# Where the g rows of looped tiles come from, and when the residual is read back, in a fused scan and expert kernel

## The chip, the cores and the metric

The kernel runs on one core of a Trainium2 chip. The metric is the device time of one execution in microseconds, the median of several runs. The engines of the core are named as the profile names them: PE is TensorE (PEld its weight loads), DVE is VectorE, ACT is ScalarE, POOL is GpSimd, SP is SyncE, which here issues DMAs. Each engine takes its own instructions in the order in which the program lists them; they meet only at semaphores.

## The reference, cut to what matters

The input is normalised once (`xn`). The result is `x` plus two branches on `xn`: a selective state-space scan and a mixture of experts.

```
def _L0_attn_ref(x, ...):                      # the scan branch
    xn = (x - mu) / sqrt(var + 1e-05) * norm_w + norm_b
    delta, B_ssm, C_ssm = split(xn @ x_proj_w.T, [R, R + N])
    delta = softplus(delta @ dt_proj_w.T + dt_proj_b)
    A = -exp(A_log)
    C_used = C_ssm[:, arange(L) % 64, :]
    def step(h, (dt, b, xt, c)):
        dA = exp(dt[:, :, None] * A)
        h = dA * h + dt[:, :, None] * b[:, None, :] * xt[:, :, None]
        return h, einsum('bdn,bn->bd', h, c)
    y = scan(step, ...)
    return (y + x * D_param) @ out_proj_w.T

def _L0_ffn_ref(x, ...):                       # the experts: 6 of 64 for each token
    shared = relu2(x @ w_up_shared) @ w_down_shared
    route_w = _route(x, gate_w, gate_bias)
    h = einsum('th,ehi->tei', x, w1_experts)
    a = relu2(h) * route_w[:, :, None]
    return shared + einsum('tei,eih->th', a, w2_experts)

x = x + _L0_attn_ref(xn, ...) + _L0_ffn_ref(xn, ...)
```

There are 2 sequences of 1024 tokens, 256 channels (D) and 64 states (N).

## The kernel before

**Tiles.** A tile of the scan is 2 channels x 64 states on the 128 partitions and the 1024 tokens of one sequence along the row. There are 256 tiles, 32 in each of 8 blocks (`it` counts blocks, `s` tiles of a block, `i = it * 32 + s` all tiles). Every engine has a `body(it, ...)` that walks the steps `s` in the same order, so "step i" means the part of an engine's program that belongs to tile i; how far the engines stand apart is set by semaphores.

**One tile.** For tile c, PE spreads dt over the partitions into PSUM (`bcast_dt`, two matmuls of `spread`, L1349, in step c-2, once scan c-2 is done, as there are two such PSUM tiles). ACT turns it into the decay `exp(dt * A)` in place (`decay`, L843, in step c-2). The input term is g x B, with g = dt x xn. DVE runs the scan itself (L1172), which waits for the product and then for the decay. PE contracts eight finished tiles with C in the next group of eight steps (`y_rows`, L1338; in the loop in the steps whose number is 1, 3 and 5 mod 8, `YPART`).

**Where g x B is made.** In tiles 0 to 31 and from 231 on (`LATE`), and in every fourth tile between (`i % 4 == 3`), PE spreads g into PSUM banks 4 and 5 and DVE multiplies it (`product`, L1149 or L1154). The other 150 tiles are POOL's (L678, in step c-4). POOL does not read PSUM, so its g rows are brought to SBUF in one of two ways:

- by DMA (`load_g`, L465, issued by SP in step c-8): two DMAs copy a row of `g_d` in DRAM to 64 partitions each, into one of four places (`gslot`, NGS = 4). In the kernel before: even tiles.
- through ScalarE (`bcast_ga`, L1372, on PE and the copy L895 on ACT): PE spreads half k of the row (512 tokens) into PSUM bank 5, ACT copies it to `GS`, which has two places. There is one bank, so a spread waits until the copy before it is done (`g_copied`). In the kernel before: tiles with `i % 4 == 1`, half 0 in step i-8, half 1 in step i-6 (`copy_step`).

PE's order in a step is: the dt spreads; a half g spread for DVE's tiles; **in odd steps the spreads of `copies`**; for the experts the second layer (L1451), the first layer (L1408) and the transposes (L1416); the y rows; **in even steps the spreads of `copies`**. ACT's order in a step is: the decay; for the experts the output copy (L913), relu (L883), square (L887) and the copy XT (L890); then the GS copies (L895).

**The experts.** In blocks 1 to 6, every second step is a slot of a pair of expert tiles (128 tokens each); 80 pairs pass through, one slot in 14 is left empty (`PAIR_SLOT`). In one even step PE transposes the newest pair, runs the first layer of the one before and the second layer of the one before that. For each pair SP loads two experts' weights (`load_weights`, L519, 2 x 256 KB), the tokens (`load_inputs`, L509) and stores the outputs (L593), with three buffers. The first three pairs are loaded in step 36, behind a wait for POOL's scatter of the tokens (L543).

**Queues.** SP issues nearly all DMAs, in program order: in each step a piece of the residual if one is due (`again_piece`, L538), the loads of dt and g parts (`load_sub`, L457, every fourth step), `load_g`, the stores of y (L531) and, in odd steps, the experts' DMAs.

**The residual.** After the shared expert, ACT leaves `shared + D * x` in X, and SP stores it to `xs_d` (L537), since X becomes the four places of `gslot`. It is read back into XN in 16 pieces of 128 KB (L540): piece k in tile `AGAIN + AGAIN_STEP * k`, which is 70, 78, ... 190. DVE waits for all 16 ahead of the first of its row sums (`combine`, L1189), in tile 226. From tile 216 on POOL also gathers the experts' rows (L702).

Of the kernel before, what the change touches and what calls it, by code (L numbers as in the profile page):

```python
# [22 lines left out]
N = 64  # L23
# [12 lines left out]
SL = NBATCH * PAIRS  # L36
GRP = 8
PRE = 1
NPRE = PRE * SL
LATE = (BLK - 1) * SL + 7  # L40
# [14 lines left out]
NPK = 4  # L55
NGS = 4
GSLEAD = 8
YPART = {1: (0, 6), 3: (6, 11), 5: (11, 16)}
YSPREAD = {0: (0, 2), 1: (2, 5), 2: (5, 7), 3: (7, 9), 4: (9, 12), 5: (12, 14), 6: (14, 16)}
assert LATE == (BLK - 1) * SL + GSLEAD - 1 and NMT >= (T * TOPK + EXPERTS * (P - 1)) // P  # L60
PARTS = 3
ROWS = PARTS * 2 * SUB
RING = 18
AGAIN, AGAIN_STEP = 2 * SL + 6, 8


def state_space_and_experts(nc, x, xprojT, dtT, vecs, A_l, outT, gateT, gbias, w_up, w_down, w_exp, out):
# [5 lines left out]
    with ctx:  # L73
# [31 lines left out]
        GS = sb("GS", [P, 2, L])  # L105
# [126 lines left out]
        u_pool = sem("u_pool")  # L232
# [47 lines left out]
        def vector_tile(i):  # L280
            return i < NPRE or i >= LATE or i % 4 == 3

        def on_gpsimd(it, c):
            return not vector_tile(it * SL + c) if isinstance(it, int) else c % 4 != 3

        def by_gpsimd(it, c):

            if isinstance(it, int):
                return sum(not vector_tile(i) for i in range(it * SL + c))
            return (it - PRE) * (SL // 4 * 3) + c // 4 * 3 + min(c % 4, 3)  # L290
# [7 lines left out]
        def by_dma(it, c):  # L298

            if isinstance(it, int):  # L300
                return sum(not vector_tile(i) and i % 2 == 0 for i in range(it * SL + c))
            return (it - PRE) * (SL // 2) + (c + 1) // 2

        def by_act(it, c):

            if isinstance(it, int):
                return sum(not vector_tile(i) and i % 4 == 1 for i in range(it * SL + c))
            return (it - PRE) * (SL // 4) + (c + 2) // 4

        def dma_slot(c):  # L310
            return c // 2 % NGS

        def act_slot(c):
            return c // 4 % 2

        def g_rows_dma(it, c):
            return on_gpsimd(it, c) and c % 2 == 0

        def g_copy_act(it, c):
            return on_gpsimd(it, c) and c % 4 == 1  # L320

        def two_g(it, c):

# [8 lines left out]

        def copy_step(i, k):

            return {(NPRE + 1, 0): 28, (NPRE + 1, 1): 29, (NPRE + 5, 0): 30}.get((i, k), i - 8 + 2 * k)

        def copies(it, s):

            n = it * SL + s if isinstance(it, int) else 3 * SL + s
            return [(k, i - n + s) for i in range(n, n + 10) for k in range(2)  # L340
                    if NPRE <= i < LATE and i % 4 == 1 and copy_step(i, k) == n]

        def spread_out(it):

# [76 lines left out]
        def _(sp):  # L421
# [39 lines left out]
            def load_g(block_no, c):  # L461

                b, pair = c // PAIRS % NBATCH, c % PAIRS
                for d2 in (1, 0):
                    sp.dma_start(gslot[dma_slot(c)][d2 * N:(d2 + 1) * N, :],  # L465
                                 g_d[bass.ds(block_no * CH + 2 * pair + d2, 1), b, :].broadcast_to((N, L)))\
                        .then_inc(s_gs[dma_slot(c)], 16)

            def store_parts(q, kind, split, first, second):
                h, b = q // 2, q % 2  # L470
# [62 lines left out]
            def body(it, moe):  # L533
                for s in range(SL):
                    if it == 0 and s == 20:
                        sp.wait_ge(sh_copied, TT)
                        sp.dma_start(xs_d.rearrange("(k p) d -> p k d", p=P), X[:, :, :]).then_inc(xs_stored, 16)  # L537
                    if again_piece(it, s) is not None:  # L538
                        k = again_piece(it, s)
                        sp.dma_start(XN[:, k, :], xs_d[k * P:(k + 1) * P, :]).then_inc(x_again, 16)  # L540
                    if it == PRE and s == 2 * FIRST - 4:

                        sp.wait_ge(scattered, 16 * TT * TOPK)  # L543
                        for p in range(MBUF):
                            load_inputs(p)
                            load_weights(experts_of(p), p)
                    if s % PAIRS == 0:

                        if not beyond(it, s + PAIRS):
                            sp.wait_ge(scan_done, it * SL + s)  # L550
                            load_rates(it + s // PAIRS, 1 - s // PAIRS)
                    if s % SUB == 0:
                        q = s // SUB + NPK - 1
                        if not beyond(it, q * SUB):
                            sp.wait_ge(dt_bcast, it * SL + (q - NPK + 1) * SUB + 1)
                            load_sub(it + q // (SL // SUB), q % (SL // SUB))
                    c = s + GSLEAD
                    if not beyond(it, c) and g_rows_dma(it, c):
                        n = by_gpsimd(it, c - 2 * NGS)
                        sp.wait_ge(xs_stored, 16)  # L560
                        if not isinstance(n, int) or it * SL + c - 2 * NGS >= NPRE:
                            sp.wait_ge(u_pool, n + 3)
                        load_g(it + c // SL, c % SL)
                    if s % GRP == GRP - 1:
                        F = it * 4 + s // GRP - 1
                        if not (isinstance(F, int) and F < 0):
                            ps_, pblk = ((s - GRP), it) if s >= GRP else (s - GRP + SL, it - 1)
                            store_group(F, pblk, ps_)
                    if it == BLK - 1 and s == 2 * GRP - 1:

                        sp.wait_ge(u_pool, by_gpsimd(BLK, 0) + 2)
                        for par in range(2):
                            sp.wait_ge(s_ys[par], 32 * ((BLK - 1) * 2))
                        sp.dma_start(yT[:, 0, :, :], ys_d[0:P, :, :]).then_inc(s_y[0], 16)
                        sp.dma_start(yT[0:P - CH, 1, :, :], ys_d[P:D - CH, :, :]).then_inc(s_y[1], 16)
                    if it == BLK - 1 and s == 26:

                        for par in range(2):
                            sp.wait_ge(s_ys[par], 32 * (BLK * 2 - 1))
                        sp.dma_start(yT[P - CH:, 1, 0, :], ys_d[D - CH:D, 0, :]).then_inc(s_y[2], 16)  # L580
                    if moe and s % 2 == 1:
                        n = (it - PRE) * (SL // 2) + s // 2
                        done, taken = pair_in(n - 2), pair_in(n)
                        if done is not None and done + MBUF < NPAIR:
                            es = experts_of(done + MBUF)
                            sp.wait_ge(moe_L2, done + 2)
                            load_weights(es, done + MBUF)
                        if taken is not None and taken + MBUF < NPAIR:
                            sp.wait_ge(moe_T, taken + 1)
                            load_inputs(taken + MBUF)  # L590
                        if done is not None:
                            sp.wait_ge(moe_out, done + 3)
                            sp.dma_start(yg_d[done * 2 * P:(done + 1) * 2 * P, :].rearrange("(u p) d -> p u d", p=P),  # L593
                                         YO[:, done % MBUF, :, :]).then_inc(s_mo[done % MBUF], 16)
# [25 lines left out]
        def _(pool):  # L620
# [46 lines left out]
            def body(it):  # L667
                for s in range(SL):
                    c = s + GLEAD
                    if not beyond(it, c) and on_gpsimd(it, c):  # L670
                        rows = gslot[dma_slot(c)] if g_rows_dma(it, c) else GS[:, act_slot(c), :]
                        if g_rows_dma(it, c):
                            pool.wait_ge(s_gs[dma_slot(c)], (by_dma(it, c) - dma_slot(c)) * 32 // NGS + 32)
                        else:
                            pool.wait_ge(g_copied, 2 * by_act(it, c) + 2)
                        pool.wait_ge(scan_done, it * SL + c - 3)
                        b = c // PAIRS % NBATCH
                        nc.gpsimd.tensor_tensor(U[:, c % 4, :], rows, B2[:, b * L:(b + 1) * L],  # L678
                                                ALU.mult).then_inc(u_pool, 1)
# [51 lines left out]
        def _(act):  # L731
# [137 lines left out]
            def body(it, moe):  # L869
                for s in range(SL):  # L870
# [19 lines left out]
                        nc.scalar.copy(XT[:, :, :, :].rearrange("p u k t -> p (u k t)"), ps[:, 6, :]).then_inc(moe_xT, 1)  # L890
                    for k, c in copies(it, s):
                        act.wait_ge(ga_bcast, 2 * by_act(it, c) + k + 1)
                        if k == 0 and not (isinstance(it, int) and it * SL + c - 8 < NPRE):
                            act.wait_ge(u_pool, by_gpsimd(it, c - 8) + 3)
                        nc.scalar.copy(GS[:, act_slot(c), 512 * k:512 * k + 512], ps[:, 5, :]).then_inc(g_copied, 1)  # L895
                    if it == BLK - 1 and s in (20, 21):
                        if s == 20:
                            act.wait_ge(s_y[0], 16)
# [628 lines left out]
```

## Time and profile before

| | |
|---|---|
| median of 3 runs | 972.57 us (969.83 to 2469.65) |
| profiled execution | 978.74 us |
| its span, first to last instruction | 977.0 us |
| mean granted TensorE clock | 0.867 |
| busy: PE, DVE, ACT, POOL | 788.4, 865.9, 576.4, 572.0 us |
| DMA | 217.33 MB, mean 222 GB/s |

The span is that of the profiled execution; the 1.74 us between it and that execution's time lie outside the first and last instruction. Busy times are sums over the span, over stages that differ: setup and routing until about 165 us, tiles 0 to 31 with the shared expert until 275, tiles 32 to about 210 with the experts until 783, and the late tiles with the row sums and the output projection.

### The profile page before, as it was taken

What the parts mean: (1) busy time and instruction counts of PE and PEld (TensorE: products, weight loads), DVE (VectorE), ACT (ScalarE), POOL (GpSimd) and SP (SyncE); (2) the same over time, 40 slices, a digit from 0 to 9 for tenths busy, and PEclk for the clock granted to TensorE, in tenths of its full rate; (3) what the DMA queues carried; (4) which work ended last, traced back from release to release, by engine and by line L of the source; (5) the groups of instructions that cost most, each with busy time, mean ns of one, the idle gap of its engine ahead of it and who ended that gap; (6) DMA issues with size and microseconds to landing.
All of it is one profiled execution on the core that took longest, in us unless ns stands there. A gap on an engine that the chain in (4) does not pass through costs nothing.

```text
span 977.0 us, 19231 instructions
## 1 busy us (share of the span) xinstructions
PE 788.4 (81%) x6887; PEld 491.2 (50%) x6888; DVE 865.9 (89%) x725; ACT 576.4 (59%) x897; POOL 572.0 (59%) x381
## 2 busy tenths in 40 slices
PE   2966954697675998898989889978998986886988
PEld 2634632253232665665666656655665653343446
DVE  7699699999996999799989889978998899898992
ACT  3562135433354887687777778767777775443540
POOL 5000528775585765556656565565675669877750
PEclk9989986787555999899999999989999996777679
DMA  9659605535538999999999999999999985246433
GB/s 328 228 201 341 206 27 172 205 108 175 169 96 216 257 312 276 276 270 311 264 294 302 264 278 291 281 264 259 290 273 296 305 232 143 81 119 187 115 90 95
DMA packets 178446, 217.33 MB, mean 222 GB/s; under 512 B 50705, under 2 KB 137618, under 8 KB 178130
## 3 DMA queue, kind: packets, MB, share of 16 engines
q1 hardware_dynamic: 169138, 190.93, 69.6%
q0 software_dynamic: 9216, 25.18, 8.3%
q8 instruction: 57, 0.93, 0.4%
q14 instruction: 35, 0.29, 0.1%
HBM read 144.61 MB, written 71.30 MB: 221 GB/s over the span
## 4 chain that ended last, share of the span: by engine, by line
PE 29%; SPq 17%; DVE 10%; issue 10%; DMA 10%; POOL 5%; ACT 3%; DVEq 0%; POOLq 0%; ACTq 0%
PE ps L1338 11%; DMA WE<-w_exp_dram 7%; DVE H L1172 5%; SPq L465 4%; PE ps L1349 4%; DVE U L1149 4%; PE ps L1408 4%; PE ps L1451 3%; SPq L514 3%; POOL U L678 3%; SPq L519 3%; PE ps L1416 2%; SPq L509 2%; PE ps L1467 1%; POOL WE L702 1%
## 5 line engine op out<-in xcount | busy, mean ns | idle before, releaser
L1172 DVE TENSOR_TENSOR_SCAN H<-ps,U 128x1024 f32<-128x1024 f32 x256 | 581.4, 2283 | 44.4 <-ACT ps L843 39.9
L843 ACT ACTIVATE ps<-ps,Acur 128x1024 f32<-128x1024 f32 x256 | 278.8, 1089 | 206.0 <-PE ps L1349 202.4
L678 POOL TENSOR_TENSOR U<-X,B 128x1024 f32<-128x1024 f32 x100 | 237.0, 2371 | 186.0 <-DMA X<-g_d 157.8
L1338 PE MATMUL ps<-H,CB 128*32 128x128 f32 x4096 | 246.6, 396 | 0.0
L1349 PE MATMUL ps<-PK,sel 24*128 24x512 bf16 x824 | 154.2, 435 | 110.0 <-DVE H L1172 82.2
L1338 PEld LDWEIGHTS ps<-H,CB 128*32 128x32 f32 x4096 | 139.7, 130 | 86.7 <-issue 37.1
L1349 PEld LDWEIGHTS ps<-PK,sel 24*128 24x128 bf16 x824 | 44.1, 93 | 221.8 <-issue 210.2
L664 POOL DMA_INDIRECT xg_d<-XN,slot x96 | 98.6, 1027 | 67.9 <-DVE slot L1129 27.7
L678 POOL TENSOR_TENSOR U<-GS,B 128x1024 f32<-128x1024 f32 x50 | 119.7, 2394 | 9.6 <-DVE H L1172 7.2
L1408 PE MATMUL ps<-XT,WE 128*128 128x128 f32 x640 | 92.6, 291 | 21.7 <-DMA WE<-w_exp_dram 21.4
L1408 PEld LDWEIGHTS ps<-XT,WE 128*128 128x128 f32 x640 | 87.1, 203 | 34.4 <-issue 31.5
L1451 PE MATMUL ps<-WE,AS 128*128 128x256 f32 x320 | 92.3, 412 | 0.4 <-ACT XT L890 0.4
L1154 DVE TENSOR_TENSOR U<-ps,B 128x512 f32<-128x512 f32 x98 | 65.5, 668 | 12.4 <-PE ps L1349 12.3
L702 POOL DMA_INDIRECT WE<-yg_d,slot x66 | 63.5, 962 | 18.8 <-issue 17.6
L1149 DVE TENSOR_TENSOR U<-ps,B 128x1024 f32<-128x1024 f32 x57 | 68.3, 1199 | 4.7 <-PE ps L1349 4.6
L1451 PEld LDWEIGHTS ps<-WE,AS 128*128 128x128 f32 x320 | 55.2, 192 | 23.3 <-issue 18.3
L895 ACT COPY GS<-ps 128x512 f32<-128x512 f32 x100 | 59.8, 598 | 7.3 <-PE ps L1349 7.3
L711 POOL TENSOR_TENSOR U<-H,U 128x1024 f32<-128x1024 bf16 x6 | 12.6, 2133 | 81.2 <-DVE H L1080 81.2
L1416 PE MATMUL ps<-ident,XG 128*128 128x128 f32 x320 | 54.4, 297 | 5.3 <-ACT YO L913 5.3
L883 ACT ACTIVATE RL<-ps 128x256 f32<-128x256 f32 x80 | 30.7, 384 | 46.0 <-PE ps L1408 46.0
L890 ACT COPY XT<-ps 128x512 f32<-128x512 f32 x80 | 45.8, 573 | 6.4 <-PE ps L1416 6.1
L913 ACT COPY YO<-ps 128x512 f32<-128x512 f32 x80 | 47.4, 592 | 1.8 <-PE ps L1451 1.8
(185 smaller groups left out, 744.9 us busy)
## 6 DMA issues: line engine op xcount, KB each, us to landing
X<-g_d SPq DMA_DIRECT2D x200, 256.0 KB, 6.3
WE<-w_exp_dram SPq DMA_DIRECT2D x160, 256.0 KB, 4.9
xg_d<-CB SPq DMA_DIRECT2D x20, 1024.0 KB, 10.7
XG<-xg_d SPq DMA_DIRECT2D x80, 256.0 KB, 6.5
yg_d<-YO SPq DMA_DIRECT2D x80, 256.0 KB, 6.3
PK<-pk_d SPq DMA_DIRECT2D x64, 128.0 KB, 5.7
pk_d<-H SPq DMA_DIRECT2D x12, 256.0 KB, 3.7
X<-x_dram SPq DMA_DIRECT2D x4, 512.0 KB, 5.7
```

What stands on the lines that cost most here:

```text
L664: pool.indirect_dma_start(xg_d, bass.IndirectOffsetOnAxis(ap=slot[:, k, t:t + 1].bitcast(u32), axis=0), XN[:, t, :], None).then_inc(scatte ...
L678: nc.gpsimd.tensor_tensor(U[:, c % 4, :], rows, B2[:, b * L:(b + 1) * L], ALU.mult).then_inc(u_pool, 1)
L702: pool.indirect_dma_start(row(n), None, yg_d, bass.IndirectOffsetOnAxis(ap=slot[:, k, t:t + 1].bitcast(u32), axis=0))\
L843: nc.scalar.activation(a_tile(c), a_tile(c), ACT.Exp, scale=Acur[:, b, pair:pair + 1]).then_inc(a_ready, 1)
L1149: V.tensor_tensor(U[:, c % 4, :].rearrange("p (a c) -> p a c", a=2), ps[:, 4:6, :], B2[:, b * L:(b + 1) * L].rearrange("p (a c) -> p a c", ...
L1154: V.tensor_tensor(U[:, c % 4, 512 * k:512 * k + 512], ps[:, 4, :], B2[:, b * L + 512 * k:b * L + 512 * k + 512], ALU.mult).then_inc(g_used, 1)
L1172: V.tensor_tensor_scan(H[:, (s // GRP % 2) * GRP + s % GRP, :], a_tile(s), U[:, s % 4, :], 0.0, ALU.mult, ALU.add).then_inc(scan_done, 1)
L1338: ins = mm(o, CB[:, b, 16 * j + i, :], hb[:, :, :, 16 * j + i], start=(i == 0), stop=(i == 15))
L1349: return mm(ps[:, bank, :], sel[32 * g:32 * g + ROWS, c % SUB, :], PK[32 * g:32 * g + ROWS, c // SUB % NPK, :], start=True, stop=True)
L1408: ins = mm(ps[:, 4, u * P:(u + 1) * P], W1[:, middle % MBUF, u, k, :], XT[:, u, k, :], start=(k == 0), stop=(k == 1))
L1416: ins = nc.tensor.transpose(ps[:, 6, k * P:(k + 1) * P], XG[:, taken % MBUF, k // 2, k % 2 * P:(k % 2 + 1) * P], ident[:, :])
L1451: ins = mm(ps[:, 6, u * D:(u + 1) * D], AS[:, u, :], W2[:, p % MBUF, u, :], start=True, stop=True)
```

## The change

The POOL tiles between 32 and 231 get their g rows by their number mod 8: 0, 2 and 5 by DMA, 1, 4 and 6 through ScalarE (3 and 7 stay DVE's). The places of `gslot` and `GS` are now given out by a count of tiles, and the waits ahead of a reuse (`products_before_reuse`) are for the product of the tile that had the same place before. The two halves of a tile that goes through ScalarE are copied in steps i-7 and i-6, none ahead of step 29 but the first half of tile 33 (28). The residual's pieces are read back in tiles 208 to 223, one in each.

```
-AGAIN, AGAIN_STEP = 2 * SL + 6, 8
+AGAIN, AGAIN_STEP = 6 * SL + 16, 1
+BY_DMA, BY_ACT = (0, 2, 5), (1, 4, 6)

         def by_dma(it, c):
             if isinstance(it, int):
-                return sum(not vector_tile(i) and i % 2 == 0 for i in range(it * SL + c))
-            return (it - PRE) * (SL // 2) + (c + 1) // 2
+                return sum(not vector_tile(i) and i % 8 in BY_DMA for i in range(it * SL + c))

         def by_act(it, c):
-            if isinstance(it, int):
-                return sum(not vector_tile(i) and i % 4 == 1 for i in range(it * SL + c))
-            return (it - PRE) * (SL // 4) + (c + 2) // 4
-
-        def dma_slot(c):
-            return c // 2 % NGS
-
-        def act_slot(c):
-            return c // 4 % 2
+            return sum(not vector_tile(i) and i % 8 in BY_ACT for i in range(it * SL + c))
+
+        def dma_slot(it, c):
+            return by_dma(it, c) % NGS
+
+        def act_slot(it, c):
+            return by_act(it, c) % 2

         def g_rows_dma(it, c):
-            return on_gpsimd(it, c) and c % 2 == 0
-
-        def g_copy_act(it, c):
-            return on_gpsimd(it, c) and c % 4 == 1
+            return on_gpsimd(it, c) and c % 8 in BY_DMA
+
+        def products_before_reuse(it, c, kinds, places):
+            same = [i for i in range(NPRE, it * SL + c) if not vector_tile(i) and i % 8 in kinds]
+            return by_gpsimd(0, same[-places]) + 1 if len(same) >= places else 0

         def copy_step(i, k):
-            return {(NPRE + 1, 0): 28, (NPRE + 1, 1): 29, (NPRE + 5, 0): 30}.get((i, k), i - 8 + 2 * k)
+            return {(NPRE + 1, 0): 28}.get((i, k), max(i - 7 + k, 29))

         def copies(it, s):
...
-                    if NPRE <= i < LATE and i % 4 == 1 and copy_step(i, k) == n]
+                    if NPRE <= i < LATE and i % 8 in BY_ACT and copy_step(i, k) == n]

     # SP, in a step
                     if not beyond(it, c) and g_rows_dma(it, c):
-                        n = by_gpsimd(it, c - 2 * NGS)
+                        n = products_before_reuse(it, c, BY_DMA, NGS)
                         sp.wait_ge(xs_stored, 16)
-                        if not isinstance(n, int) or it * SL + c - 2 * NGS >= NPRE:
-                            sp.wait_ge(u_pool, n + 3)
+                        if n:
+                            sp.wait_ge(u_pool, n + 2)
                         load_g(it + c // SL, c % SL)

     # POOL, ahead of a product
-                            pool.wait_ge(s_gs[dma_slot(c)], (by_dma(it, c) - dma_slot(c)) * 32 // NGS + 32)
+                            pool.wait_ge(s_gs[dma_slot(it, c)], by_dma(it, c) // NGS * 32 + 32)

     # ACT, in a step
                     for k, c in copies(it, s):
                         act.wait_ge(ga_bcast, 2 * by_act(it, c) + k + 1)
-                        if k == 0 and not (isinstance(it, int) and it * SL + c - 8 < NPRE):
-                            act.wait_ge(u_pool, by_gpsimd(it, c - 8) + 3)
-                        nc.scalar.copy(GS[:, act_slot(c), 512 * k:512 * k + 512], ps[:, 5, :]).then_inc(g_copied, 1)
+                        n = products_before_reuse(it, c, BY_ACT, 2)
+                        if k == 0 and n:
+                            act.wait_ge(u_pool, n + 2)
+                        nc.scalar.copy(GS[:, act_slot(it, c), 512 * k:512 * k + 512], ps[:, 5, :]).then_inc(g_copied, 1)
```

## Rows read from the trace of the kernel before

**Rows 1.** Busy by stage: start:end, us, PE, PEld, DVE, ACT, POOL, clock, DMA, GB/s

```profile
325.00:783.00 458.00, 413.17 (x4241) 278.31 (x4240) 410.45 (x241) 348.71 (x560) 284.41 (x121) 0.96 1.04 283
783.00:824.00 41.00, 30.06 (x345) 17.69 (x344) 40.38 (x25) 26.70 (x37) 31.44 (x17) 0.83 0.77 203
```

**Rows 2.** Waits, 325 to 783 us: total us, times, longest

```profile
POOL U L678 <- DMA X<-g_d: 147.5, 64, 5.5
...
DVE H L1172 <- ACT ps L843: 31.7, 81, 0.8
...
PE ps L1408 <- DMA WE<-w_exp_dram: 21.4, 17, 4.6
```

**Rows 3.** Busy by eight tiles, columns as rows 1; four of 20 sets, their sum

```profile
345.92:367.49 21.57, 20.61 (x219) 13.95 (x218) 20.51 (x13) 17.80 (x30) 14.25 (x6) 1.00 1.06 306
...
459.15:479.93 20.78, 19.00 (x202) 12.26 (x201) 20.24 (x13) 16.11 (x26) 12.49 (x7) 0.92 1.00 272
...
639.89:667.23 27.34, 21.63 (x214) 14.67 (x212) 20.65 (x13) 17.93 (x30) 17.14 (x8) 0.88 1.01 262
...
758.63:782.59 23.96, 21.92 (x219) 15.19 (x219) 20.65 (x13) 17.92 (x30) 15.11 (x7) 0.93 1.06 297
sum 458.12, PE 413.29 PEld 278.37 DVE 410.57 ACT 348.71 POOL 284.94; mean PE 20.66 PEld 13.92 DVE 20.53 ACT 17.44 POOL 14.25
```

**Rows 4.** Timeline of PE, tiles 58 to 64: start us, duration us, engine, line

```profile
356.05 1.05 PE L1408 MATMUL ps<-XT,WE 128*128 128x128 f32 x8
356.98 0.63 PE L1416 MATMUL ps<-ident,XG 128*128 128x128 f32 x4
357.54 0.51 PE L1349 MATMUL ps<-PK,sel 24*128 24x512 bf16 x4
357.98 2.36 PE L1338 MATMUL ps<-H,CB 128*32 128x128 f32 x40
...
368.01 0.63 PE L1416 MATMUL ps<-ident,XG 128*128 128x128 f32 x4
368.58 0.49 PE L1349 MATMUL ps<-PK,sel 24*128 24x512 bf16 x4
369.92 0.39 PE L1349 MATMUL ps<-PK,sel 24*128 24x512 bf16 x2 [0.86 <-DVE H L1172]
```

**Rows 5.** Timeline of ACT and DVE in the same stretch

```profile
357.88 0.57 ACT L890 COPY XT<-ps 128x512 f32<-128x512 f32 x1
358.34 1.09 ACT L843 ACTIVATE ps<-ps,Acur 128x1024 f32<-128x1024 f32 x1
...
359.35 0.60 ACT L895 COPY GS<-ps 128x512 f32<-128x512 f32 x1
...
359.54 4.65 DVE L1172 TENSOR_TENSOR_SCAN H<-ps,U 128x1024 f32<-128x1024 f32 x2 [0.28 <-ACT ps L843]
```

**Rows 6.** DMA issues: KB each, median us from issue to landing

```profile
X<-g_d SPq DMA_DIRECT2D x200, 256.0 KB, 6.3
...
XN<-xs_d SPq DMA_DIRECT2D x16, 128.0 KB, 7.2
```

**Rows 7.** Timeline of all engines, 303 to 315 us

```profile
303.68 0.59 SPq L457 DMA_DIRECT2D PK<-pk_d  x1
...
304.37 3.23 SPq L465 DMA_DIRECT2D X<-g_d  x4
...
309.05 0.60 PE L1349 MATMUL ps<-PK,sel 24*128 24x512 bf16 x1 [6.41 <-DMA PK<-pk_d]
...
311.30 2.38 POOL L678 TENSOR_TENSOR U<-X,B 128x1024 f32<-128x1024 f32 x1 [10.29 <-DMA X<-g_d]
...
314.18 2.29 DVE L1172 TENSOR_TENSOR_SCAN H<-ps,U 128x1024 f32<-128x1024 f32 x1 [7.31 <-ACT ps L843]
```

**Rows 8.** Timeline of DVE, about tile 226

```profile
831.34 0.79 DVE L1192 SCALAR_TENSOR_TENSOR XN<-WE,wn,XN 128x256 f32<-128x256 f32 x1
```

**Rows 9.** Timeline of PE after a late expert weight

```profile
508.13 2.05 PE L1408 MATMUL ps<-XT,WE 128*128 128x128 f32 x8 [1.16 <-DMA WE<-w_exp_dram]
509.98 1.06 PE L1416 MATMUL ps<-ident,XG 128*128 128x128 f32 x4
```

More of the change, by code:

```diff
@@ L463, in load_g @@
                 b, pair = c // PAIRS % NBATCH, c % PAIRS
+                n = dma_slot(block_no, c)
                 for d2 in (1, 0):
-                    sp.dma_start(gslot[dma_slot(c)][d2 * N:(d2 + 1) * N, :],
+                    sp.dma_start(gslot[n][d2 * N:(d2 + 1) * N, :],
                                  g_d[bass.ds(block_no * CH + 2 * pair + d2, 1), b, :].broadcast_to((N, L)))\
-                        .then_inc(s_gs[dma_slot(c)], 16)
+                        .then_inc(s_gs[n], 16)
             def store_parts(q, kind, split, first, second):
@@ L670, in body @@
                     if not beyond(it, c) and on_gpsimd(it, c):
-                        rows = gslot[dma_slot(c)] if g_rows_dma(it, c) else GS[:, act_slot(c), :]
+                        rows = gslot[dma_slot(it, c)] if g_rows_dma(it, c) else GS[:, act_slot(it, c), :]
                         if g_rows_dma(it, c):
-                            pool.wait_ge(s_gs[dma_slot(c)], (by_dma(it, c) - dma_slot(c)) * 32 // NGS + 32)
+                            pool.wait_ge(s_gs[dma_slot(it, c)], by_dma(it, c) // NGS * 32 + 32)
                         else:
```

## The prediction, made before the changed kernel was run

> **What bounds the kernel now.** I read the busy time by stage first, then the waits, then the loop eight tiles at a time, then one set of eight on PE, ACT and DVE. The stage to look at is 325 to 783 us, where tiles 48 to 208 run beside the experts: it is 47% of the span, and there the 16 DMA engines show a share of 1.04 at 283 GB/s, with PE (413 of 458 us) and DVE (410 of 458) at 90% each [rows 1]. So three resources stand close together, and the shares alone don't say which one a change would move.
>
> The waits say more [rows 2]. The longest is POOL's for g rows, 147.5 us, and it looks like the thing to remove. It is not: POOL has slack, and the scan waits for ACT's decay (31.7 us) and not for POOL. The wait that stops the chain is PE's for expert weights, 21.4 us: PE takes its work in order, so a late weight tile also holds up the next spread of dt, ACT's decay and the scan behind it.
>
> Cut into sets of eight tiles, the loop has two speeds [rows 3]. Sets without a late weight take 21.57 us (one like it is the first of the five), or 20.78 where a pair slot is empty (every 14th, line 359; five of the sets); sets with one take up to 27.34. The 20 sets take 458.1 us together. Fifteen at 21.5 and five with an empty slot at 20.9 would be 427.0, so late weights cost **31.1 us**. The DMA share is 1.00 to 1.07 in all the sets shown, and the late weights come in bursts, as a backlog does.
>
> One undisturbed set shows what holds its 21.57 us: PE. On the two-step pattern, the transposes at 356.98 are followed at once by the spreads at 357.54 and the y rows at 357.98, with no wait [rows 4]; ACT's XT copy, decay and GS copy follow each other, and the scan at 359.54 starts 0.11 us after its decay ends [rows 5]. PE waits for DVE once in a set, 0.86 us at 369.92, in the step without y rows.
>
> **The change, part by part.** Of the 150 POOL tiles, DMA feeds 75 where it fed 100, and ACT 75 where it fed 50.
>
> *Bytes removed.* 25 tiles fewer are 50 fewer DMAs of 256 KB, 13.1 MB; 16 of 128 KB, 2.1 MB, leave the loop for tiles 208 to 223 [rows 6]. Per set in the loop that is 0.52 + 0.13 of 283 GB/s x 22.9 us = 6.48 MB: 10% less, or 20.6 us of DMA time per set at the rate seen. That is under any pace that PE will keep, so the backlog should not build. Gain between 0 and -31.1 us. I take **-27**: a set like the 21.57 one still meets a few tenths, so 0.2 x 20 stays. SP issues 66 DMAs fewer in the loop; that shortens only the queue ahead of the same weights and is in this term.
>
> *A copy's round trip, put ahead of the y rows.* This is the cost that the change adds, and it is one of order, not of work. ACT-fed tiles go through one PSUM bank (5): spread half 0, copy, spread half 1, copy. Before, the halves were two steps apart, both in odd steps. Now they are one step apart (i-7, i-6). For residue 1 half 0 is spread at the end of step 2 and half 1 early in step 3, ahead of the y rows; PE must wait there for the copy, and the copy stands behind XT in ACT's order. From the rows: XT starts at 357.88; what follows it starts 0.46 later (358.34), a GS copy takes 0.60, so it ends at 358.94; with the 0.11 us of decay to scan as the nearest handover, half 1 is spread at 359.05 and the y rows start some 0.35 later, at 359.40 instead of 357.98: **+1.4 us**, in PE's order, and everything after it follows. ACT's decay goes 0.46 later too, which lies inside that.
> Residue 6 has the same trip from step 6 to step 7, since its half 0 waits for residue 4's half 1. Shifted by the 11.03 us between the transposes (356.98, 368.01), the copy ends at 369.97 and PE goes on at 370.08, with the next dt spread right behind, near 370.15. PE waited until 369.92 there anyway, so only **+0.25** shows. Residue 4's other half falls in between without a trip. The two added spreads: the four at 357.54 take 0.51 and the two at 369.92 take 0.39, so 0.06 each, **+0.1**.
> That is 1.75 per set, 20 x 1.75 = **+35**. Bounds: 0, if PE finds these waits covered as it does 0.86 us today, and 20 x 3.0 = +60, if both trips count in full. I take the value of the undisturbed set, since the sets will be undisturbed ones.
> The 50 added copies are 30 us of ACT, busy 349 of 458 us: hidden, but for the place above. The reuse of the two GS slots now waits for the product of the tile five or six back, which POOL may start after scan i-9 or i-10, while the copy comes after scan i-7: covered while POOL is not late by over two tiles.
>
> *The start of the loop.* SP issues the next dt/g parts at 303.68 and g rows at 304.37, behind the first experts; PE stands 6.41 us at the spread of tile 49, POOL 10.29 us for tile 44's rows, and scan 44 starts after 7.31 us [rows 7]. After the change tile 44 is fed by ACT, and tile 49's first spread comes at the end of step 42, not early in step 41; scan 44 goes ahead and the stall moves to tile 45, one scan of 2.29 and a little more. Against it, tiles 33, 36 and 38 are spread one behind the other in steps 29 to 32, each waiting for the copy before. Net **-2**, between -7.3 and +2.
>
> *The residual at tiles 208 to 223.* 16 DMAs at one per step, where the DMA share is 0.77 [rows 1]; landing takes 7.2 us [rows 6], and the first reader is DVE's combine at 831.34 [rows 8], while step 223 lies before 824. **0**, up to +3 if they delay the gathers beside them.
>
> Sum: -27 + 35 - 2 + 0 = **+6 us** on the profiled execution's 978.74 us. That one lies 0.6% above the median of the runs, 972.57; +6 on the median is 979.
>
> **The rivals.**
> *Faster: the round trips are covered.* With weights in time PE might have the room, and only the spreads and the step 7 remainder (0.3 a set) would show: -27 + 6 - 2 = -23, 950 us. For it: the 0.86 us that PE waits today. Against it: in step 3 the rows show no wait at all. Chance 0.22.
>
> *Slower: PE's clock falls at the new waits.* The granted clock is 1.00 in the undisturbed sets and 0.88 to 0.93 in sets with a late weight or an empty slot [rows 3]. After 1.16 us of waiting at 508.13, eight L1408 matmuls took 2.05 us, and 1.05 elsewhere [rows 4, 9]; the transposes took 1.06 against 0.63. So a fall to the lower level (1.2 of 2.4 GHz) in the experts' step costs 1.0 + 0.4 = 1.4 us. The new waits are about 1.1 us long and come twice a set; one fall a set is +28, 1007 us. It decides from 0.7 us a set, one fall in two sets. Against it: the 0.86 us wait leaves the clock at 1.00. Chance 0.20. The Trainium skill, "TensorE: Matmul & The Clock Gate" (What's actually happening), says that the throttled state is the default and that activity releases it; the trace agrees in that its lower clock stands in sets with waits.
>
> *Slower: the weights stay late.* If their lateness is the order on SP and not the backlog, fewer bytes buy nothing: 0 + 35 - 2 = +33, 1006 us. Against it: the same issue order runs sets at 21.57 without a wait. Chance 0.07. "DMA: Bandwidth & Descriptors" of the Trainium skill (Specifications) gives about 358 GB/s of HBM per core, and 283 is seen; by that the queue would not be full and the sum would be +33 rather than +6. The share of 1.04 speaks against it.
>
> **How the numbers follow.** My case, the trips cost 1.75 a set and the weights come in time: 0.51, with 965 to 990 as its own range. About 2% is what a measurement of this kernel tells from no change, 953 to 992. The faster rival lies on its edge and mostly beyond; the two slower ones are beyond. So faster 0.22, same 0.50, slower 0.28. The range takes in the faster case and most of the slower ones: 948 to 1006.
>
> **What would show it.** Right: waits of PE's L1408 for weights nearly gone, DMA share under 1, all sets between 22.5 and 24 us, a new wait of L1349 for ACT's GS copy of about 1.1 us twice a set, y rows in step 3 starting 1.4 us later behind the transposes. Wrong: sets at 21.5 (the trips are covered), granted clock under 0.9 in most sets (the clock rival), L1408 still waiting some 20 us (weights), or a new wait of the scan for POOL or of ACT for a GS slot, which I cost at nothing.

## Result: slower by 2.6%, and the profile after

The changed kernel takes 997.97 us (median of 10 runs, 993.46 to 999.24) against 972.86 us for the kernel before (median of 10 runs; but for one of 2469.65, they lie between 966.04 and 982.26). The ratio is 1.0257, with a 95% interval of 1.0225 to 1.0289. The time lies inside the range of 948 to 1006, but that is owed to the range's width: it is beyond the 965 to 990 of the main case, in the part held open for the slower rivals (0.28 for slower, 0.50 for no difference), and the rise is four times the +6 us of the sum. The ratio of each experiment below is to runs of the kernel before made beside it, with slow runs (over 1.5% above the fastest) left out.

The profiled execution after took 996.47 us, its span is 994.9. The thing that was to go has gone. The chain of work that ended last, by engine, in the page of the kernel before:

```profile
PE 29%; SPq 17%; DVE 10%; issue 10%; DMA 10%; POOL 5%; ACT 3%; DVEq 0%; POOLq 0%; ACTq 0%
```

and in that of the changed kernel:

```profile
PE 45%; ACT 13%; DVE 11%; issue 9%; POOL 4%; DMA 2%; SPq 1%; DVEq 0%; POOLq 0%; ACTq 0%
```

The stage from 325 to 783 us in the changed kernel (busy by stage, columns as rows 1):

```profile
325.00:783.00 458.00, 406.58 (x4102) 266.32 (x4104) 395.12 (x230) 351.99 (x577) 274.26 (x116) 0.95 0.89 246
```

The waits in the same stage of the changed kernel (total us, times, longest):

```profile
DVE H L1174 <- ACT ps L844: 57.8, 84, 1.2
POOL U L679 <- ACT GS L897: 52.6, 15, 4.6
PE ps L1351 <- ACT GS L897: 37.2, 38, 1.1
...
PE ps L1418 <- ACT YO L915: 12.6, 20, 1.3
```

PE's wait for expert weights, 21.4 us before [rows 2], is in the list no more; POOL's 147.5 us for g rows neither. The DMA share fell from 1.04 to 0.89 [rows 1], and the chain, which held 17% SPq and 10% DMA before, is now mostly PE and ACT. In their place stands a wait that did not exist: the spreads (L1351) for ACT's GS copy, 37.2 us in 38 times, two in each set of eight, none over 1.1. PE's transposes wait 12.6 us for ACT's output copy, and the scan waits 57.8 us for ACT's decay where it waited 31.7.

Sets of eight tiles of the changed kernel show what this does to the pace (busy by set, columns as rows 1):

```profile
344.91:368.52 23.61, 21.02 (x221) 14.04 (x220) 20.54 (x13) 18.78 (x32) 14.27 (x6) 1.00 0.98 268
...
440.14:464.76 24.62, 22.04 (x221) 14.77 (x220) 20.65 (x12) 18.80 (x32) 14.28 (x6) 0.93 0.93 261
464.76:488.32 23.56, 20.54 (x204) 12.65 (x203) 20.55 (x13) 17.05 (x28) 14.28 (x6) 0.86 0.77 216
...
798.98:822.67 23.69, 20.52 (x200) 12.12 (x198) 20.54 (x12) 16.55 (x27) 14.27 (x6) 0.86 0.71 183
```

The first is the set that took 21.57 us before [rows 3]. The third has an empty pair slot and took 20.78; it gains nothing from its missing work now. The last is the one from tile 208 on, 20.60 us before. The 20 sets from tile 48 to 208 take 477.58 us (321.40 to 798.98), 19.5 more than the 458.12 before. The rest of the span: the start up to tile 48 is 3.1 us shorter, the set from 208 on 3.1 longer, the part behind it 1.6 shorter; together 17.9, the difference of the spans (994.9 and 977.0).

The timeline of PE and ACT in the changed kernel shows both trips (start us, duration us, engine, line; in brackets the idle time before and what ended it):

```profile
345.47 0.63 PE L1418 MATMUL ps<-ident,XG 128*128 128x128 f32 x4
346.04 0.42 PE L1351 MATMUL ps<-PK,sel 24*128 24x512 bf16 x4
347.57 0.52 PE L1351 MATMUL ps<-PK,sel 24*128 24x512 bf16 x3 [1.11 <-ACT GS L897]
348.02 1.13 PE L1453 MATMUL ps<-WE,AS 128*128 128x256 f32 x4
348.98 1.05 PE L1410 MATMUL ps<-XT,WE 128*128 128x128 f32 x8
350.57 0.63 PE L1418 MATMUL ps<-ident,XG 128*128 128x128 f32 x4 [0.54 <-ACT YO L915]
351.13 0.60 PE L1351 MATMUL ps<-PK,sel 24*128 24x512 bf16 x4
...
356.61 0.63 PE L1418 MATMUL ps<-ident,XG 128*128 128x128 f32 x4
357.17 0.60 PE L1351 MATMUL ps<-PK,sel 24*128 24x512 bf16 x4
358.71 0.37 PE L1351 MATMUL ps<-PK,sel 24*128 24x512 bf16 x1 [0.94 <-ACT GS L897]
359.01 2.36 PE L1340 MATMUL ps<-H,CB 128*32 128x128 f32 x40
...
348.32 0.61 ACT L897 COPY GS<-ps 128x512 f32<-128x512 f32 x1
348.80 1.11 ACT L844 ACTIVATE ps<-ps,Acur 128x1024 f32<-128x1024 f32 x1
349.81 0.62 ACT L915 COPY YO<-ps 128x512 f32<-128x512 f32 x1
...
357.51 0.57 ACT L891 COPY XT<-ps 128x512 f32<-128x512 f32 x1
357.97 0.59 ACT L897 COPY GS<-ps 128x512 f32<-128x512 f32 x1
358.45 1.10 ACT L844 ACTIVATE ps<-ps,Acur 128x1024 f32<-128x1024 f32 x1
```

In step 3 the y rows (359.01) start 2.40 us behind the transposes (356.61); before it was 1.00 [rows 4]. That is the +1.40 that the prediction worked out, and ACT's copy stands behind XT as it said. Nothing in the y rows depends on that copy: they wait because a spread ahead of them does. The Trainium skill, "PSUM — Partial Sum Buffer" (Engine vs sequencer instructions), says that matmuls start and complete in program order; the trace agrees, 0.94 us of idle PE with 40 ready y-row matmuls behind it. In steps 6 and 7 the dt spread's group ends and the second layer starts at 348.02, 2.55 behind the transposes. Then comes a wait that the prediction did not name: the copy of 348.32 holds the next decay, that holds the output copy (349.81), and the transposes, which follow a first layer that ended at about 350.03, stand 0.54 us for it. The change did not make this wait: the kernel before has it at the same place once its weights come in time (the run with fewer bytes, below).

### The profile page after: what moved, and what is told of

It is laid out like the page before. It is cut to its first block, busy times and chain, and to the rows that moved or that the text cites. A ratio compares the mean times of both kernels' runs of the same rounds, so it can differ in the third digit from the quotient of the medians.

```text
span 994.9 us, 19381 instructions
## 1 busy us (share of the span) xinstructions
PE 801.4 (81%) x6937; PEld 490.2 (49%) x6938; DVE 867.8 (87%) x725; ACT 599.6 (60%) x947; POOL 573.4 (58%) x381
## 4 chain that ended last, share of the span: by engine, by line
PE 45%; ACT 13%; DVE 11%; issue 9%; POOL 4%; DMA 2%; SPq 1%; DVEq 0%; POOLq 0%; ACTq 0%
PE ps L1340 18%; PE ps L1453 8%; PE ps L1351 7%; PE ps L1410 6%; DVE H L1174 6%; ACT ps L844 4%; DVE U L1151 4%; ACT GS L897 3%; PE ps L1418 3%; POOL U L679 2%; ACT RL L884 2%; PE ps L1469 1%; POOL WE L703 1%; ACT YO L915 1%; ACT XT L891 1%
## 5 line engine op out<-in xcount | busy, mean ns | idle before, releaser
L1351 PE MATMUL ps<-PK,sel 24*128 24x512 bf16 x874 | 171.8, 434 | 130.2 <-DVE H L1174 62.5
L679 POOL TENSOR_TENSOR U<-X,B 128x1024 f32<-128x1024 f32 x75 | 180.4, 2405 | 111.6 <-DVE H L1174 102.9
L679 POOL TENSOR_TENSOR U<-GS,B 128x1024 f32<-128x1024 f32 x75 | 177.5, 2367 | 102.6 <-ACT GS L897 54.7
L1351 PEld LDWEIGHTS ps<-PK,sel 24*128 24x128 bf16 x874 | 43.6, 93 | 252.7 <-issue 245.3
L1453 PE MATMUL ps<-WE,AS 128*128 128x256 f32 x320 | 99.3, 437 | 0.0
L897 ACT COPY GS<-ps 128x512 f32<-128x512 f32 x150 | 89.5, 596 | 4.2 <-PE ps L1351 4.2
L1410 PE MATMUL ps<-XT,WE 128*128 128x128 f32 x640 | 86.6, 279 | 0.0
L703 POOL DMA_INDIRECT WE<-yg_d,slot x66 | 63.2, 958 | 18.8 <-issue 16.8
L1453 PEld LDWEIGHTS ps<-WE,AS 128*128 128x128 f32 x320 | 59.7, 207 | 26.0 <-issue 20.4
L1418 PE MATMUL ps<-ident,XG 128*128 128x128 f32 x320 | 51.9, 286 | 13.9 <-ACT YO L915 13.8
L712 POOL TENSOR_TENSOR U<-H,U 128x1024 f32<-128x1024 bf16 x6 | 12.6, 2140 | 80.7 <-DVE H L1082 80.7
L1418 PEld LDWEIGHTS ps<-ident,XG 128*128 128x128 f32 x320 | 35.2, 145 | 21.7 <-issue 19.6
```

Source lines behind the costliest of these rows:

```text
L703: pool.indirect_dma_start(row(n), None, yg_d, bass.IndirectOffsetOnAxis(ap=slot[:, k, t:t + 1].bitcast(u32), axis=0))\
L897: nc.scalar.copy(GS[:, act_slot(it, c), 512 * k:512 * k + 512], ps[:, 5, :]).then_inc(g_copied, 1)
L1351: return mm(ps[:, bank, :], sel[32 * g:32 * g + ROWS, c % SUB, :], PK[32 * g:32 * g + ROWS, c // SUB % NPK, :], start=True, stop=True)
L1410: ins = mm(ps[:, 4, u * P:(u + 1) * P], W1[:, middle % MBUF, u, k, :], XT[:, u, k, :], start=(k == 0), stop=(k == 1))
L1418: ins = nc.tensor.transpose(ps[:, 6, k * P:(k + 1) * P], XG[:, taken % MBUF, k // 2, k % 2 * P:(k % 2 + 1) * P], ident[:, :])
L1453: ins = mm(ps[:, 6, u * D:(u + 1) * D], AS[:, u, :], W2[:, p % MBUF, u, :], start=True, stop=True)
```

## The experiments

My theory: the copies' round trip, as an order on PE and ACT, costs the time, and the bytes give back less than it. The rivals: the added copies and spreads as work; PE's clock; the residual's new place; weights that stay late. The last two runs give both engines a new order; the others change less, in the kernel before or in the changed one.

### The trip alone: the kernel before with both halves in steps i-7 and i-6

```
-    ... .get((i, k), i - 8 + 2 * k)
+    ... .get((i, k), i - 7 + k)
```

> The kernel before (four of eight tiles by DMA, two through ScalarE) with its copies in steps i-7 and i-6: the round trips of steps 2 to 3 and 6 to 7 without one added copy and without bytes removed. My theory: waits of about 1.1 us for GS copies twice a set, sets at 23 to 24 us, late weights mostly gone because that pace leaves the DMA time, 988 to 1000 us. Rival, the added work: 970 to 976 us, as before.

Measured: 1002.72 us, ratio 1.0288 [1.0207 to 1.0369]. Two of its waits from 325 to 783 us:

```profile
PE ps L1349 <- ACT GS L895: 35.1, 39, 1.0
...
PE ps L1416 <- ACT YO L913: 12.8, 20, 1.3
```

Two of its sets (columns as rows 1):

```profile
349.87:373.19 23.32, 20.92 (x219) 13.95 (x218) 20.45 (x13) 17.75 (x30) 14.25 (x6) 1.00 1.03 303
...
492.36:516.73 24.37, 22.00 (x219) 14.76 (x218) 20.56 (x12) 17.77 (x30) 14.29 (x6) 0.93 1.01 281
```

With the split of before, four tiles by DMA and two through ScalarE, and no copy added, the new order alone makes the kernel slower. The 20 sets take 476.21 us, as many as in the change (477.58), and as there ten of them show the second row's clock of 0.93. That the time is a little above the range that I gave comes from outside them: tile 48 starts 2.2 us later than before, and the set from tile 208 on takes 23.99 us (20.60 before). PE does not wait for weights here either: at 23 to 24 us a set all bytes of before fit. So weights in time, in the change, are no proof that fewer bytes were needed.

### The residual's place alone, on either kernel

```
-AGAIN, AGAIN_STEP = 2 * SL + 6, 8        # kernel before; the other way round on the changed one
+AGAIN, AGAIN_STEP = 6 * SL + 16, 1
```

> The kernel before with the residual read back at tiles 208 to 223 alone: 2.1 MB of about 130 leave the loop, 0.13 of 6.48 MB a set. If the loop waits for DMA bytes: up to 0.46 us a set, 963 to 970 us. If late weights are a matter of issue order: within 3 us of the kernel before. If late residual pieces disturb the gathers: above 975 us.

> The changed kernel with the residual read back at tiles 70 to 190 as before: 2.1 MB back in the loop. My theory: DMA has room at 23.5 us a set, 996 to 1000 us, no difference. If DMA still sets the pace: 1003 to 1010 us. If the late residual reads slow the gathers of the tail: 990 to 995 us.

Measured: on the kernel before 974.16 us, ratio 1.0031 [0.9987 to 1.0076]; on the changed kernel, read back at tiles 70 to 190 again, 997.66, ratio to before 1.0245 [1.0185 to 1.0304]. Neither moved: the changed kernel takes 997.97 us with the new place, on the kernel before the interval leaves no gain of over 0.13%, and what I had hoped of the 2.1 MB there was wrong.

### The bytes alone: the kernel before with 25 tiles' g rows cut short

```
-    dma_start(gslot[...][..., :], g_d[..., b, :]...)
+    m = 16 if c % 8 == 4 else L
+    dma_start(gslot[...][..., 0:m], g_d[..., b, 0:m]...)
```

> The kernel before with the DMAs of g rows of tiles 4 mod 8 kept in number and place but cut to 16 of 1024 tokens (so these tiles' input is wrong): 25% of the g bytes leave, and no spread, copy or wait is changed. My theory: late weights gone, sets at 21.4 to 21.7 us, 942 to 952 us; the measured gain is what bytes alone are worth. If lateness is SP's issue order: 968 to 976 us.

Measured: 958.89 us, ratio 0.987 [0.9768 to 0.9972]: less gain than I expected. Two of PE's waits in this kernel from 325 to 783 us:

```profile
PE ps L1417 <- ACT YO L914: 10.9, 21, 1.0
PE ps L1409 <- DMA WE<-w_exp_dram: 5.6, 4, 2.3
```

An undisturbed set of it and the longest one (columns as rows 1):

```profile
432.95:454.52 21.57, 20.37 (x219) 14.12 (x218) 20.51 (x12) 17.82 (x30) 14.25 (x6) 1.00 1.01 279
...
584.90:611.40 26.50, 21.98 (x220) 15.45 (x221) 20.72 (x13) 17.89 (x30) 15.90 (x7) 0.94 1.00 284
```

Twenty sets take 437.48 us in this execution, 20.6 less than in that of before, with 5.6 us of the 21.4 of waiting left in four places. Against before's median the gain is 1.3%, some 13 us (3 to 23). That would fit late weights that cost an ordinary run of before less than the one I had read, but the interval takes in 20.6 too.

The transposes wait for the output copy 21 times here, 10.9 us, without one added copy; in the kernel before it was 4.5 us in seven times, as a wait for weights often stood in its place.

### All spreads of copies at the end of PE's step

```
     # in odd steps, ahead of the experts and the y rows
-    for k, c in copies(it, s): bcast_ga(it, c, k)
...
     # behind the y rows
-    if s % 2 == 0:
+    if True:
```

> The changed kernel with every spread of copies at the end of PE's step, behind the y rows, in odd steps too; bytes, copies and spreads stay. My theory (the copy's round trip ahead of the y rows costs the time): waits of L1349's spreads for GS copies nearly gone from PE, sets of eight at 21.6 to 22.2 us, 955 to 968 us, below the kernel before. Rival, the added work (50 copies on ACT, 50 spreads on PE) costs it: 990 to 1000 us.

Measured: 985.71 us, ratio 1.0117 [1.0023 to 1.0211], some 18 us above the range that was expected. Two waits in this kernel from 325 to 783 us:

```profile
ACT GS L897 <- PE ps L1351: 44.0, 39, 1.6
...
PE ps L1415 <- ACT YO L915: 20.6, 42, 1.2
```

A full set of it (columns as rows 1):

```profile
344.12:367.09 22.97, 20.71 (x219) 13.78 (x218) 20.54 (x13) 18.57 (x32) 14.28 (x6) 1.00 1.03 289
```

The trip ahead of the y rows is gone; of the trip from step 6 to step 7, 17.6 us in 19 times are left. PE waits for ACT's output copy twice a set, once more than with fewer bytes. A copy that is spread late stands, in ACT's order, ahead of the next decay and output copy, and ACT waits 44.0 us for such spreads. So ACT has room by its total (352 of 458 us busy in the change), but a late copy still holds what stands behind it.

### Only the first trip taken out: residue 1's half 1 behind the y rows

```
-    bcast_ga(it, c, k)                                         # ahead, in odd steps
+    if not (c % 8 == 1 and k == 1 and it * SL + c != NPRE + 1): bcast_ga(it, c, k)
...
+    if s % 2 == 0 or (c % 8 == 1 and k == 1 and it * SL + c != NPRE + 1): ...   # behind the y rows
```

> The changed kernel with one spread moved: half 1 of the tiles 1 mod 8 is spread behind the y rows of step 3, not ahead of them; all else as changed. My theory now: the wait ahead of the y rows is 1.4 us a set (PE, transposes to y rows 2.40 us against 1.00), but the copy then stands ahead of the next decay and output copy on ACT, and the transposes wait some 0.4 us for that copy: -1.0 us a set, 972 to 980 us. If the trip's wait is the whole cost: 965 to 970. If the order costs nothing: 995 to 1000.

Measured: 965.54 us, ratio 0.9912 [0.9877 to 0.9948]. PE's wait for the GS copies that is left in this kernel, from 325 to 783 us:

```profile
PE ps L1351 <- ACT GS L897: 20.8, 20, 1.1
```

A full set of it, and the one from tile 208 on (columns as rows 1):

```profile
343.52:366.16 22.64, 20.68 (x221) 13.89 (x220) 20.54 (x12) 18.71 (x32) 14.28 (x6) 1.00 1.02 282
...
771.17:792.00 20.83, 18.63 (x197) 10.91 (x195) 20.37 (x13) 16.37 (x27) 14.23 (x6) 1.00 0.84 212
```

One spread in a set of eight tiles was moved past the y rows, and the ratio fell by 3.5 points, more than the whole loss. The 20 waits left are the second trip's. The time is what the expectation gave for the trip's wait as the whole cost, but the full sets follow its other answer: they are 0.97 us shorter (22.64 against 23.61; -1.0 was expected), and the transposes wait for the output copy 38 times, 19.7 us. The rest is what went with the trip: none of the twelve full sets shows a fallen clock, where five did, and the set from tile 208 on takes 20.83 us, not 23.69.

### Only the second trip taken out: residue 6 one step later

```
+    if i % 8 == 6 and i > NPRE + 8: return i - 6 + k           # copy_step; half 1 behind the y rows
```

> The changed kernel with the tiles 6 mod 8 spread at the end of step 0 and behind the y rows of step 1, so no spread waits in step 7 for a copy of step 6; the first trip stays. My theory: PE waits for the scan in step 7 in its place, so 0.3 us a set at most, 988 to 996 us. If both trips cost alike (1.1 us of wait each): 970 to 978 us.

Measured: 997.73 us, ratio 1.0241 [1.0182 to 1.03], as slow as the change. PE's wait for the scan in this kernel, from 325 to 783 us:

```profile
PE ps L1353 <- DVE H L1176: 20.9, 20, 1.8
```

An undisturbed set of it (columns as rows 1):

```profile
442.84:466.40 23.56, 21.24 (x221) 14.15 (x220) 20.54 (x12) 18.74 (x32) 14.33 (x6) 1.00 0.95 262
```

The expectation missed: in the place of the second trip PE waits for the scan, as it did before [rows 4], and an undisturbed set is as long as with the trip. So taking out the second trip gained no time while the first was there. That the trip itself costs nothing isn't shown: the run also puts residue 6's half 1 behind the y rows of step 1, and 17 of its 20 sets show a clock under 1.00, where the change has 12.

### A new order for both engines

Residue 1 goes back to two steps apart (i-8, i-6). Residues 4 and 6 have half 0 spread behind the y rows of step i-9, copied by ACT behind the next step's output copy, and half 1 in step i-7. Bytes, copies and products are those of the change.

```
+    if i > NPRE + 8: return (i - 8 + 2 * k) if i % 8 == 1 else (i - 9 + 2 * k)      # copy_step
...
+    def after_rows(it, c, k): return k == 0 and c % 8 in (4, 6) and it * SL + c > NPRE + 8
...
     # PE, behind the y rows
+    if s % 2 == 0 or after_rows(it, c, k): bcast_ga(it, c, k)
...
     # ACT, behind the output copy of the next step
+    for k, c in copies(it, s - 1):
+        if after_rows(it, c, k): copy_half(it, c, k)
```

> The changed kernel's sources with another order of the six half rows in a set: early in the steps 1, 3, 5 and 7 and behind the y rows in the steps 3 and 5, so that no spread directly follows the copy it waits for; the two copies behind the y rows stand on ACT behind the next step's output copy, not ahead of its decay. My theory (order, not work): sets at 21.6 to 22.0 us, waits of spreads for GS copies gone, 955 to 965 us, below both kernels. Rival (the third tile's work): 985 us or more, as with all spreads last.

Measured: 956.45 us, ratio 0.9817 [0.976 to 0.9874]: as expected, and faster than both kernels. A full set of this kernel and the one from tile 208 on (columns as rows 1):

```profile
348.38:370.36 21.98, 20.78 (x221) 14.20 (x221) 20.54 (x12) 18.54 (x32) 14.26 (x6) 1.00 1.05 293
...
762.98:783.55 20.57, 18.35 (x199) 11.05 (x197) 20.21 (x13) 16.29 (x27) 14.20 (x6) 1.00 0.91 221
```

No wait of a spread for a GS copy is left in the loop. Its waits from 303 to 325 us hold this one:

```profile
PE ps L1366 <- DMA PK<-pk_d: 5.7, 1, 5.7
```

At the start PE stands for tile 49's g part again, as before [rows 7], since this order spreads it early in step 41; tiles 40 to 47 take 27.25 us (27.72 before) where the change took 24.58. The last run gives tiles up to 49 the change's steps (`NPRE + 17` for `NPRE + 8`).

> The kernel of e8, but tiles up to 49 keep the change's own steps, so that tile 49's first half is spread at the end of step 42 and not early in step 41. It tests the term for the start of the loop. If that term is the place of tile 49's spread, as the prediction has it, tiles 40 to 47 take about 24.6 us, as in the changed kernel, and not 27.3 as in e8 and in the kernel before; PE's wait of 5.7 us for the g part at step 41 is gone; the other sets stay at 21.7 to 21.9; the median is some 2 to 3 us below e8's, 952 to 956. If the start's gain belongs to something else (tile 44's rows through ScalarE, which e8 has too), tiles 40 to 47 stay at about 27 and the time at e8's 956.

Measured: 952.35 us, ratio 0.9782 [0.9694 to 0.987]. Tiles 40 to 47 take 24.24 us. Of the wait for tile 49's part, the waits of this kernel from 303 to 325 us hold only this:

```profile
PEld ps L1366 <- DMA PK<-pk_d: 0.3, 1, 0.3
```

A full set of it (columns as rows 1):

```profile
431.32:453.19 21.87, 20.67 (x221) 14.10 (x221) 20.50 (x12) 18.52 (x32) 14.28 (x6) 1.00 1.03 287
```

So the start's gain is the place of tile 49's spread, and this is the fastest version measured: the change's sources of g, with an order in which the spreads of the loop all but never wait for a GS copy (0.7 us, once). PE still waits for ACT's output copy, 11.5 us in 21 times, as with fewer bytes.

## Why the prediction came out as it did

This last kernel moves the same bytes and makes the same copies as the change; only their order differs. So it splits the 19.5 us of the 20 sets. They take 477.58 us in the change, 435.56 in it (321.36 to 756.92), 458.12 before, of which 427.0 were the prediction's sets without late weights. **Order: +42.0. Added spreads and copies: +8.6. Late weights: -31.1.** The last two lean on 427.0, which is about 1.5 us too low: only two of the 20 sets hold a whole empty slot, and the other three slots lie across six sets, of which the undisturbed ones took 21.33 to 21.53.

From +6 to the +25.1 us between the medians: -4.1 for the weights, +15.6 for the trips and the added work, -1.1 for the start, +3.1 for the set from tile 208 on, -1.6 behind it, and +7.2 from the two profiled executions to the medians.

- **What bounds the loop: right.** The wait to look at was PE's for weights, and POOL's 147.5 us was worth nothing; it went, and POOL simply waits for DVE and ACT.
- **Late weights, -27: they go, but the term was mis-sized for the median.** In the execution read, all 31.1 us go; the 4 us that I kept back did not remain. In the change itself fewer bytes and the slower pace can't be told apart, as with that pace all bytes of before fit too; in the last kernel no wait for weights is left at 21.85 us a set. The trouble is the next step: **+6 was moved unchanged to the median.** That execution lay 5.9 us above its median, and the spread of before's runs (966 to 982 us) against the change's (993 to 999) fits late weights that vary from run to run; so an ordinary run had about 25 us of them to give, 31.1 less 5.9, if all of the excess is theirs. The spans differ by 17.9, the medians by 25.1. The run with fewer bytes on the kernel before would fit (13 us, 3 to 23), but doesn't settle it.
- **The copies' round trip, +35: mechanism right, the term mis-sized; it came to 50.6.** The first trip was put at 1.42 us and measures 1.40. Seven full sets at clock 1.00 take 23.57 us on average against 21.85 in the last kernel: 1.72 a set for the order, where I had 1.65. The rest has three parts. Five full sets at clock 0.93 cost 0.92 us more each, 4.6. In the eight sets with fewer pairs the order costs 16.8 us, not 13.2; seven of them show a clock under 1.00 in the change and three in the last kernel, which is about that difference. And the added spreads and copies, put at 0.1 a set, cost about 0.3: a full set takes 21.85 us where one of before took 21.51, and with both trips in place 23.57 where the run with no added copy took 23.28.
- **The added spreads, 0.06 each: too low.** Of the 0.29 us between 23.28 and 23.57, 0.21 lie in one group of spreads on PE, which is four (351.13, 0.60 us, above) where the run with no added copy has three:

```profile
451.26 0.39 PE L1349 MATMUL ps<-PK,sel 24*128 24x512 bf16 x3
```

- **The 50 added copies: hidden, as said.** The transposes' wait for the output copy is no price of theirs: it is 12.6 us in the change, 12.8 with both trips and no added copy, 10.9 with fewer bytes alone.
- **The set from tile 208 on, costed at nothing: +3.1.** My twenty sets ended there, but pairs and copies run on to about tile 214; in the last kernel the set takes 20.71 us.
- **The second trip, 0.25 a set: the steps show it (2.55 us from transposes to second layer, 2.23 before), the time does not.** Taking it out gained nothing while the first was there.
- **The start, -2: it was -3.1, in the way foretold.** Scan 44 starts at 307.02, no longer at 314.18 [rows 7], and scan 45 waits 2.87 us for POOL at 313.65. PE's wait for the next part is 2.14 us where it was 6.41.
- **The residual, 0: right,** by both runs that moved it alone. **The two GS places, 0: right;** POOL waits 52.6 us for copies, but the scan waits for no product there.

*The rivals.* "The trips are covered" falls: they are there twice a set, and 37.2 us long. "The weights stay late" falls with the wait of L1408. "PE's clock falls" is true in part: not one fall a set, but in five of the twelve full ones, about 0.9 us each, and in seven of the eight with fewer pairs. It comes at another place than I put it. The timeline of PE in such a set of the changed kernel:

```profile
453.94 0.37 PE L1351 MATMUL ps<-PK,sel 24*128 24x512 bf16 x1 [0.94 <-ACT GS L897]
454.25 2.36 PE L1340 MATMUL ps<-H,CB 128*32 128x128 f32 x40
456.54 0.61 PE L1351 MATMUL ps<-PK,sel 24*128 24x512 bf16 x2
457.08 1.91 PE L1453 MATMUL ps<-WE,AS 128*128 128x256 f32 x4
458.82 1.05 PE L1410 MATMUL ps<-XT,WE 128*128 128x128 f32 x8
```

Busy time in the stretch of these y rows and in that of the next two lines (columns as rows 1; the clock is the third number from the end):

```profile
454.25:456.54 2.29, 2.29 (x41) 1.44 (x41) 1.65 (x1) 1.06 (x2) 1.85 (x1) 0.72 1.03 290
456.54:458.82 2.28, 2.28 (x10) 1.55 (x7) 1.08 (x2) 1.09 (x1) 1.49 (x1) 0.53 1.16 323
```

The granted clock falls to the lower level (1.2 of 2.4 GHz) within the y rows, which take 2.36 us all the same, as at full clock [rows 4]. What pays is behind them: two spreads take 0.61 us (0.39 elsewhere) and the second layer 1.91 (1.13); the first layer is fast again. So a fall cost 1.0 us here, not the 1.4 that I had put on the first layer and the transposes. Why one set falls and the next, with the same waits, does not, stays open. So does whether the kernel before owes its spread from run to run to the weights alone.

## What to carry to other kernels

Before moving work between engines, look at where each new producer and its consumer stand in the in-order queues: a spread that waits for a copy holds everything behind it on its engine, and here one spread in each set of eight tiles, put behind 40 matmuls instead of ahead of them, was worth over 3%. Room by busy share is not room by order: follow the added instruction to the next one that another engine waits for. And when the term that a change removes is what varies from run to run, take it from a median run, and count every set that the cost touches, those with less work and those past the loop's end too.

## What the runs showed of the hardware

A spread taken out of its group is not a quarter of it: four together take 0.42 to 0.60 us in the changed kernel's lines above, the lone one at 358.71 takes 0.37 and holds the y rows for 0.30. The Trainium skill, "TensorE: Matmul & The Clock Gate" (Why this matters for your kernels), says that matmuls on few rows run at the same time when each has its own group of rows in the array; the trace agrees in part: four take 1.1 to 1.6 times one, and which of them share a group isn't shown here. In the set shown the granted clock fell not at a wait but behind it, while PE was busy with the y rows (0.72 in their stretch, 0.53 in the next), and these did not lengthen: the cost showed in what came after.
